# Second layer: the order in which TensorE takes scores, maxima and value products within a quad

## What was changed

The order of TensorE's instructions within a quad that has tiles is changed, and nothing else. Before it was score 0, tile 0, score 1, tile 1, value products, score 2, tile 2, score 3, tile 3. After it is score 0, score 1, tile 0, score 2, tile 1, value products, tile 2, score 3, tile 3. The other tasks stay at the ends of the same steps of the loop, and the other engines keep their orders. Quads without tiles are as they were.

```diff
+SCORES_ALONE = ((0,), (1,), (2,), (3,))
+SCORES_WITH_MAXIMA = ((0, 1), (2,), (), (3,))
...
                 for q in range(QUADS):
                     largest = max_tiles(n, q)
+                    own_scores = SCORES_WITH_MAXIMA if largest else SCORES_ALONE
                     for j in range(HEADS_AT_ONCE):
                         if attended is not None:
-                            score(attended, HEADS_AT_ONCE * q + j)
+                            for c in own_scores[j]:
+                                score(attended, HEADS_AT_ONCE * q + c)
                         for tile in largest[j:j + 1]:
                             max_score(*tile)
                         if j == 1:
                             for b, quad in pv_quad(n, q):
                                 pv(b, quad)
```

## What the kernel has to compute

```python
attn = jnp.einsum('bhnd,bhmd->bhnm', q, k) * (1.0 / np.sqrt(DK))      # second layer
attn = jax.nn.softmax(attn, axis=-1)
y = jnp.einsum('bhnm,bhmd->bhnd', attn, v)
...
x = _layernorm(x + _L0_attn_ref(x, ...))                               # b = 4, then 8 sequences
x = _layernorm(x + _L0_ffn_ref(x, ...))                                # attention, then experts
```

## The kernel as it stood

| | |
|---|---|
| time, median of three runs | 1329.96 us |
| profiled execution: time, span | 1323.73 us, 1321.9 us |
| TensorE matmul (PE) busy in the span | 1216.4 us, 92% |
| VectorE (DVE) busy | 846.6 us, 64% |
| ScalarE (ACT) busy | 882.9 us, 67% |
| from 800 to 840 us (second layer): PE, DVE, ACT busy | 38.67, 32.31, 25.18 of 40 us |
| granted TensorE clock from 800 to 840 us | 1.00 of full speed |

### Its profile

One profiled execution on the slowest core, in us unless ns is written; L12 is line 12 of the kernel. 1 busy time (PEld: TensorE's weight loads), 2 busy tenths in 40 slices (PEclk: granted clock), 3 DMA queues, 4 the chain that ended last, 5 costly groups with the idle time before them and its releaser, 6 DMA issues. The chain is left out here.

```text
span 1321.9 us, 19863 instructions
## 1 busy us (share of the span) xinstructions
PE 1216.4 (92%) x6662; PEld 617.5 (47%) x6662; DVE 846.6 (64%) x1944; ACT 882.9 (67%) x1570; POOL 276.0 (21%) x210
## 2 busy tenths in 40 slices
PE   5699999899999999999999999999786999999996
PEld 2233333333333232333434343433233899999995
DVE  4246586476574778888878788888773644444442
ACT  1488778678777566666667666766563577777775
POOL 3113213213211010221212222222121122221211
PEclk8799999999999999999999999999897999999998
DMA  4254342342344031314131313121649121111110
GB/s 158 79 145 108 108 144 78 99 144 74 103 144 144 17 121 41 99 50 99 36 111 44 113 49 113 50 85 61 203 150 295 44 73 57 50 57 53 58 52 5
DMA packets 102235, 122.54 MB, mean 93 GB/s; under 512 B 8882, under 2 KB 87986, under 8 KB 102131
## 3 DMA queue, kind: packets, MB, share of 16 engines
q1 hardware_dynamic: 79302, 89.12, 21.7%
q10 hardware_dynamic: 18400, 19.27, 4.9%
q0 software_dynamic: 4432, 12.87, 3.4%
HBM read 46.89 MB, written 24.27 MB: 54 GB/s over the span
## 5 line engine op out<-in xcount | busy, mean ns | idle before, releaser
L736 ACT ACTIVATE w_space<-bank 128x512 f32<-128x512 f32 x1024 | 554.9, 600 | 276.5 <-PE bank L508 267.3
L939 DVE TENSOR_REDUCE negm<-bank 128x1 f32<-128x512 f32 x512 | 332.0, 681 | 89.2 <-PE bank L543 87.0
L508 PE MATMUL bank<-w_space 96*128 96x512 bf16 (+1 forms) x1024 | 347.2, 385 | 27.5 <-DMA w_space<-work_space 15.0
L528 PE MATMUL bank<-w_space 128*32 128x512 f32 x2048 | 275.3, 610 | 3.1 <-DVE w_space L1095 3.1
L508 PEld LDWEIGHTS bank<-w_space 96*128 96x128 bf16 (+1 forms) x1024 | 92.4, 99 | 315.6 <-ACT w_space L736 207.5
L543 PE MATMUL bank<-w_space 96*128 96x512 bf16 x512 | 197.1, 385 | 21.0 <-DVE negm L939 15.1
L691 PE MATMUL bank<-w_space,work_space 128*128 x624 | 141.0, 379 | 0.0
L574 PE MATMUL bank<-work_space,wqkv_sb 128*128 128x512 f32 x256 | 125.6, 616 | 7.9 <-DMA wqkv_sb<-in_w_qkv_dram 6.3
L1384 POOL TENSOR_TENSOR work_space<-w_space,work_space 128x1024 bf16<-128x1024 f32 x32 | 69.0, 2158 | 280.7 <-ACT work_space L779 170.9
L691 PEld LDWEIGHTS bank<-w_space,work_space 128*128 128x128 f32 x624 | 115.6, 190 | 14.1
L543 PEld LDWEIGHTS bank<-w_space 96*128 96x128 bf16 x512 | 50.1, 98 | 110.7 <-DVE negm L939 75.7
(11 more groups left out here) (155 smaller groups left out, 1283.9 us busy)
## 6 DMA issues: line engine op xcount, KB each, us to landing
w_space<-work_space SPq DMA_DIRECT2D x372, 128.0 KB
w_space<-in_w_dram SPq DMA_DIRECT2D x14, 1024.0 KB, 16.2
work_space<-rows_dram SPq DMA_DIRECT2D x39, 256.5 KB, 2.6
work_space<-in_x_t_dram ACTq DMA_DIRECT2D x8, 512.0 KB, 3.7
work_space<-in_x_dram ACTq DMA_DIRECT2D x8, 512.0 KB, 4.5
x_dram<-xo SPq DMA_DIRECT2D x16, 256.0 KB, 4.5
h_dram<-row_sb SPq DMA_DIRECT2D x16, 256.0 KB, 3.9
work_space<-h_dram ACTq DMA_DIRECT2D x8, 512.0 KB, 3.8
```

What stands on the lines that cost most here:

```text
L508: nc.tensor.matmul(bank[:, :], k_stack[0:rows, b % 2, HEADS_AT_ONCE * g + j, kt * P:(kt + 1) * P], q_stack[0:rows, b % 2, HEADS_AT_ONCE * ...
L528: last = nc.tensor.matmul(pv_bank[VW * j:VW * (j + 1), :], v_aug[:, 1 - b % 2, at:at + VW], probs[:, q % PROBS, j, :], start=(kt == 0), st ...
L736: nc.scalar.activation(probs[:, q % PROBS, j, :], st_bank(b, c)[0][:, :], ACT.Exp, scale=SCALE).then_inc(exps, 1)
L939: ve.tensor_reduce(negm[:, c // TT, c % TT:c % TT + 1], mx_ring.bank(b, (g, c))[:, :], axis=AX.X, op=ALU.max, negate=True).then_inc(mx_rin ...
```

## Expected

Neither TensorE nor VectorE is full; they hold each other up. At most 0.22 us a quad, times 16 quads of 8 sequences, is 28 us; two thirds, 19 us off, gives 1311 us (1299 to 1327, 8 in 10).

## Timing with the edit

New time over old: 0.9946, so faster.

After the change the kernel takes 1321.17 us (median of six runs, 1318.96 to 1328.20) against 1330.38 us before (six runs, 1325.51 to 1334.63). The ratio is 0.9946, with a 95% interval of 0.9923 to 0.9969: faster by 0.5%, about 7 us (by the interval, 4 to 10 us; the medians alone differ by 9.2). The forecast was faster, by 19 us.

The account below looks back on a forecast made before the run.

Parts of the forecast that it names:

- The mechanism: Quads with tiles: one score moves from behind the value products to before the next tile 0; at most 0.22 us a quad.
- the place it was read from: The one quad shown in the trace: VectorE idles 0.84 us until tile 2; next tile 0 waits 0.63 us.
- the average wait of 0.53 us a quad: Tile weight loads waiting for a reduction, 34.7 us over 65 quads; claimed to have room for a 0.22 us score.
- the two thirds of 28 us: Share taken of the most the change could save, 0.22 us times 16 quads of 8 sequences: 19 us off.
- this exception: Quads where a projection already covers the wait gain nothing; in others VectorE is late for work of its own.
- the two that the prediction counted: In the quad shown, the tiles VectorE works off during the 1.07 us of value products before idling 0.84 us.
- The rival: Two scores in a row need two free banks; late VectorE or ScalarE costs 0.1 us a quad, about 1343 us; chance 0.09.

## Afterwards

### Why the prediction had the direction right and the size wrong

The kernel became faster by 0.5%, about 7 us, where 19 us was forecast. The main cause: only a few of the sixteen quads in a stage (a quad is four scores, four tiles for VectorE's maxima, and value products; a stage is one sequence) have a wait that one score can fill or shorten, and two quads lose. A stage of the second layer fell by 0.64 us, from 69.01 to 68.37, where the forecast took about 2.4 us. With the new order in all quads but numbers 3 and 12 (counted from 0) it fell by 0.97 us.

- **The mechanism held where it acts.** VectorE idles behind the value products, and the tile is brought forward by one score: in the place it was read from, the time between two groups of value products went from 3.31 to 3.09 us, the 0.22 us of one score. It depends on waiting for reductions: with reductions of half the columns, which leave half the keys out of the maximum (0.42 us in place of 0.68), the old order's stage fell to 65.29 us, and the new order was then longer, not shorter, by 0.40 us in the four stages at full clock.
- **The step that failed: that the average wait of 0.53 us a quad has room for a whole score, and the two thirds of 28 us that were taken from it.** First, the 0.53 us was the idle time of the weight loads, which stand ready while an earlier matmul still runs. Even in the place that it was read from, the load's 0.63 us was 0.29 us by the starts of the matmuls (870.60 to 871.11, less the 0.22 of a score). Over a stage the wait at tiles was 3.5 us by starts, 0.22 a quad. The loads' idle time even doubled, from 49.3 to 100.4 us over six stages, while the kernel became faster. Second, an average was used where the waits are concentrated: 2.7 of the 3.5 us stood in quads 1, 3, 8 and 10, and six quads had none, since a projection or another TensorE task at the end of the quad before gives VectorE the time. The prediction named this exception and sized it at a third. Together, four quads gained 0.22 to 0.24 us, two of them in waits at other tasks than tiles, two lost 0.15 and 0.21, and ten changed by 0.05 or less. Before the change a tile's weight load of 0.10 us starts at 763.12 together with the score ahead of it, and is over before the tile's matmul starts at 763.34; so a load can wait without holding a matmul. The Trainium skill, "PSUM — Partial Sum Buffer", section "Engine vs sequencer instructions", says that a weight load can overlap matmuls in flight while matmuls start in program order; this trace agrees, with that load.
- **The place it was read from was not a plain quad.** Between its tiles 0 and 1 stands a projection, so VectorE had one tile left when the value products began (one reduction of 0.69 us, at 868.82), not the two that the prediction counted, and idled 0.84 us behind it.
- **In the quads with the longest remaining waits the order is not the limit.** In quads 8 and 10 VectorE passes from other work into the reductions without a gap, and a tile that stands ready sooner is not reduced sooner: these waits were 0.68 and 0.72 us before and 0.68 and 0.66 after. In quad 1 the wait at tile 0 fell by 0.22 us, and one of 0.15 came at tile 3. Shortening the reductions themselves brought 3.7 us a stage, almost six times what the order brought.
- **The rival came true in one quad.** The prediction's case for slower was that scores are asked for sooner, need free banks, and hold back what is behind them while ScalarE is late, in most quads. In quad 3, once a stage, score 2 waits 1.3 us for the exponential three scores back, which stands behind a copy, two transfer issues and a projection's copy on ScalarE; the value products wait behind it. Much of it replaced waits that the quad had anyway, 0.86 us for reductions and 0.29 at a projection, so the quad lost 0.15 us. In quad 12 VectorE was already idle ahead of tile 0, and the tile now comes a score later: 0.21 us. With the new order in these two alone the kernel was slower, ratio 1.0035 (1.0009 to 1.0060), a stage 0.39 us longer; without it in these two it was faster than before by 0.8% (ratio 0.9924).
- **Quads can't be added up.** With the new order in only the four quads that gained, each was shorter by 0.21 or 0.22 us, but a stage was 0.41 us shorter, not the 0.88 us that the four add up to: the 0.22 us of quad 7 came back in quad 8, and most of quad 14's in quad 15. The gains belong to a run of quads joined by one chain of reductions.

Not tried: moving ScalarE's tasks in quad 2. That they delay the exponential is read from the trace; that quad 3's wait comes with the new order there is shown by the runs with and without it. Outside the steady stages the two profiled executions differ by more than the change explains: the one after is 1.9 us later at the first tile (427.5 against 425.6 us), and 2.75 us shorter in the one stage in which the one before ran 3.4 us at half the clock (granted 0.50). So the kernel's 7 us are not all shown to come from the order; 5.1 of them (eight times 0.64) are an estimate from the steady stages.

### What to carry to other kernels

When one engine's order is changed to fill another's idle time, count the places where both wait, by starts of matmuls and place by place through one whole stage at a steady clock, not by an average and not by the weight loads' idle time. Look in each place at what the earlier instruction will meet: an engine that is busy without a gap takes it no sooner, and a buffer that is asked for sooner may not be free. An instruction that waits in a queue taken in order holds all that follows, so a score moved ahead of the value products holds them too.

### What the runs showed of the hardware that was not expected

- Over the five steady stages TensorE's matmul was recorded as busy for 329.97 of 345.04 us before, idle for 15.1 us. The old order with half reductions, with the same matmuls, took 326.43 us for them: 18.6 us less, more than the recorded idle time. The Trainium skill, "Perfetto Trace Analysis", section "Identifying the Most-Contended Engine", says that matmul busy time is not a good measure of how close a kernel is to roofline; this case agrees, with these numbers.
- A reduction over 256 columns took 0.42 us against 0.68 for 512. Worked out from these two, an estimate of about 1.0 ns a column and 0.16 us besides, so half the columns saved 38% and not half.
- TensorE's granted clock fell to 0.50 (1.2 GHz) for 3.4 us in the middle of a second-layer stage, in the run of the new order with half reductions, behind a wait of TensorE of 1.40 us (794.84); the starts of a score and the next tile were then 0.37 us apart in place of 0.22. In four other stages of that run a wait of about 1.1 us at the same place was followed by no fall.
